# Graph attention: four picked tiles in sixteen, a repair loop over listed misfits, edge keys two tiles at a time

**Trace summary.** One profiled execution on the slowest core, in us unless ns is written; L12 is line 12 of the kernel. 1 busy time (PEld: TensorE's weight loads), 2 busy tenths in 40 slices (PEclk: granted clock), 3 DMA queues, 4 the chain that ended last, 5 costly groups with the idle time before them and its releaser, 6 DMA issues.

```text
span 7055.1 us, 108185 instructions
## 1 busy us (share of the span) xinstructions
PE 4520.0 (64%) x27979; PEld 3168.0 (45%) x27980; DVE 3137.9 (44%) x7560; ACT 1960.1 (28%) x5702; POOL 3280.6 (46%) x3281
## 2 busy tenths in 40 slices
PE   5577479999999688888888888433332333332333
PEld 3344245454454478788787878311111111111122
DVE  8999522121221577777777777321111122121214
ACT  0366320000000355555555555211111111111111
POOL 2487777777777566666666666111111111111110
PEclk9899789999999799999999999655555555555555
DMA  9255489999999455555555555100000000000001
GB/s 363 88 187 192 157 290 335 346 319 339 335 324 358 126 155 154 153 154 153 153 154 153 154 154 154 39 20 20 20 21 19 20 20 20 20 20 20 20 20 31
DMA packets 555648, 1019.27 MB, mean 144 GB/s; under 512 B 328999, under 2 KB 346355, under 8 KB 553672
## 3 DMA queue, kind: packets, MB, share of 16 engines
q1 hardware_dynamic: 391224, 640.83, 27.4%
q0 software_dynamic: 133200, 282.72, 13.7%
q10 hardware_dynamic: 31168, 95.09, 4.1%
HBM read 817.91 MB, written 200.41 MB: 144 GB/s over the span
## 4 chain that ended last, share of the span: by engine, by line
POOL 23%; DVE 21%; DMA 19%; issue 16%; PE 13%; DVEq 2%; ACT 1%; SPq 0%; POOLq 0%; ACTq 0%
POOL records L1032 22%; DMA kv<-kv_table,rec 12%; DMA rec<-records 7%; PE ps L1813 6%; DVE msg L1971 5%; DVE kq L1964 4%; PE ps L1828 4%; DVE kq L1963 3%; PE ps L1789 3%; DVE h L2010 1%; DVE kq L2001 1%; DVE kq L2003 1%; DVE scores L2005 1%; DVE h L1989 1%; ACT msg L1899 1%
## 5 line engine op out<-in xcount | busy, mean ns | idle before, releaser
L1736 POOL DMA_INDIRECT kv<-kv_table,rec x1616 | 1567.4, 970 | 3019.9 <-DMA rec<-records 2259.2
L1032 POOL DMA_INDIRECT records<-recs,pos x1562 | 1621.3, 1038 | 479.2 <-issue 470.7
L1154 PE MATMUL ps<-adj,mh 128*128 128x500 f16 (+1 forms) x6370 | 1308.5, 367 | 8.4 <-DVE mh L1305 7.8
L1154 PEld LDWEIGHTS ps<-adj,mh 128*128 128x128 f16 x6370 | 619.9, 97 | 676.0 <-DVE mh L1305 7.6
L1828 PE MATMUL ps<-msg,ohf 128*128 128x136 f32 x606 | 248.8, 514 | 664.8 <-DVE msg L1971 664.8
L1822 PE MATMUL ps<-identb,oh 128*128 128x128 bf16 x303 | 86.6, 286 | 823.5 <-ACT att L1893 823.5
L2001 DVE TENSOR_TENSOR kq<-kv,ps 128x128 f32<-128x128 f32 x303 | 87.1, 288 | 1032.3 <-DMA kv<-kv_table,rec 1032.3
L1940 DVE TENSOR_TENSOR oh<-iota_b,rec 128x512 bf16<-128x512 bf16 (+1 forms) x707 | 238.2, 337 | 624.5 <-DMA rec<-records 577.3
L1813 PE MATMUL ps<-msg,ohf 128*128 128x136 f32 x3232 | 453.3, 284 | 67.2 <-DVE msg L1971 67.2
L1828 PEld LDWEIGHTS ps<-msg,ohf 128*128 128x128 f32 x606 | 152.1, 312 | 753.9 <-DVE msg L1971 753.9
L1800 PE MATMUL ps<-we,at 128*128 128x128 f32 x3232 | 476.8, 275 | 0.0
(11 more groups left out here) (320 smaller groups left out, 7835.7 us busy)
## 6 DMA issues: line engine op xcount, KB each, us to landing
adj<-adj_full SPq DMA_DIRECT2D x420, 875.0 KB, 6.3
x1t<-kv_table SPq DMA_DIRECT2D x303, 256.0 KB
adj_full<-blk SPq DMA_DIRECT2D x12, 6125.0 KB
records<-deg ACTq DMA_DIRECT2D x1, 56576.0 KB, 171.1
rec<-records SPq DMA_DIRECT2D x404, 136.0 KB
kv<-kv_table,rec POOLq DMA_INDIRECT x1616, 2.7
records<-recs,pos POOLq DMA_INDIRECT x1562
recs<-in_edge_attr ACTq DMA_DIRECT2D x18, 1344.0 KB, 13.5
```

The lines of the kernel that those rows point to most:

```text
L1032: G.indirect_dma_start(out=k.rec_d, out_offset=bass.IndirectOffsetOnAxis(ap=k.pos[:, at:at + 1], axis=0), in_=k.recs[:, q, j, :], in_offse ...
L1154: last = mm(bank, mh[:, part, hi, :], adj[:, c, x * width:(x + 1) * width], start=(hi == 0 and part == 0), stop=True, skip_group_check=True)
L1736: G.indirect_dma_start(out=kv[:, q, j, :], out_offset=None, in_=k.kv_d, in_offset=bass.IndirectOffsetOnAxis(ap=rec[:, q, j, RD:RD + 1].bit ...
```

**Timings so far.**

| what | before |
|---|---|
| time, median of 3 | 7057.97 us (7055.73 to 7063.91) |
| the profiled execution: time, span | 7056.86 us, 7055.1 us |
| mean granted TensorE clock | 0.796 of full speed |
| PE, DVE, ACT, POOL busy | 64%, 44%, 28%, 46% of the span |
| kv gathers by GpSimd | 1,616 |
| chain that ended last, largest shares | POOL 23%, DVE 21%, DMA 19%, issue 16%, PE 13% |

**Computes.**

```python
src = src[_o]; dst = dst[_o]          # _o = argsort(dst)
...
row, col = (edge_index[0], edge_index[1])
Qr = Q[row]
scores = (Qr * K[col]).sum(-1) * inv_sqrt_dk
ef = (edge_attr @ we + be).reshape(-1, H, DK)
scores = scores + (Qr * ef).sum(-1) * inv_sqrt_dk
es = jnp.exp(scores)
denom = jax.ops.segment_sum(es, row, num_segments=n)
w = es / (denom[row] + 1e-08)
msg = w[..., None] * V[col]
out = jax.ops.segment_sum(msg, row, num_segments=n).reshape(n, -1)
return out @ wo + bo
```

**Modification.**

`PICKS` gets the fourth value, so that the first tile of every group is picked by TensorE and a quarter of all tiles is. The repair loop runs once for each misfit: VectorE takes the smallest entry of a list (a tile's own number if it is a misfit, 65,536 more if not), raises it, and writes the number where the engines load it into registers. The edge keys of two tiles, which share a transposed operand, come from one product with 256 columns in place of two with 128.

```diff
-PICKS = (0, 1, 2)
+PICKS = (0, 1, 2, 3)
...
-        total = of(xin, 8)[0:1, :]
+        total, chosen = of(xin, 8)[0:1, :], of(xin, 8)[0:1, :].bitcast(I32)
+        left, hits = (of(xin, len(PICKS) * NQ)[0:1, :].rearrange("p (x q) -> p x q", q=NQ) for _ in range(2))
...
-        AGAIN_DVE = {"started": 1, "marked": 2, "added_key": 3, "multiplied": 4, "scored": 5, "message": 6, "added": 7}
+        AGAIN_DVE = {w: n + 2 for n, w in enumerate(("found", "equal", "removed", "over", "listed", "marked", "added_key", "multiplied", "scored", "message",
+                                                     "added"))}
...
         def again(eng, engine, what):
 
-            most = nc.values_load(k.gb[0:1, LEAD + NPR + 11:LEAD + NPR + 12], engines=(engine,), min_val=0, max_val=NQ)
-            with eng.Fori(0, most) as i:
-                for x, q in enumerate(PICKS):
-                    what(eng.snap(i * R + q), eng.snap(i * len(PICKS) + x))
+            most = nc.values_load(k.gb[0:1, LEAD + NPR + 11:LEAD + NPR + 12], engines=(engine,), min_val=0, max_val=len(PICKS) * NQ)
+            quads = quads_on(engine)
+            with eng.Fori(0, most) as n:
+                what(n, eng.snap(quads + n))
+
+        def group_again(engine):
+            return nc.values_load(chosen[0:1, 0:1], engines=(engine,), min_val=0, max_val=NG - 1,
+                                  skip_runtime_bounds_check_because="the list holds no others")
...
-            def load_again(g, n):
-                by_dve(sp, "started", n)
-                sp.dma_start(rec[:, 0, 0, :], k.rec_d[bass.ds(g * GE, P), :]).then_inc(R_["loaded"], 16)
+            def load_again(n, round_):
+                by_dve(sp, "listed", n)
+                sp.sem_inc(sem("rec_gated"), 1)
+                g = group_again(ENG.SP)
+                sp.dma_start(rec[:, 0, 0, :], k.rec_d[bass.ds(g * GE, P), :]).then_inc(rl[0], 16)
...
-                for j in range(GT):
-                    chosen = q in PICKS and j == 0
-                    last = mm(PS[:, 4 + q % S, j * P:(j + 1) * P], at[:, q % S, j // 2, :], we[:, j % 2, :], start=True, stop=not chosen)
-                    if chosen:
+                pick = q in PICKS
+                for j in range(0, GT, 2):
+                    last = mm(PS[:, 4 + q % S, j * P:(j + 2) * P], at[:, q % S, j // 2, :], we[:, :, :].rearrange("p j d -> p (j d)"),
+                              start=True, stop=not (pick and j == 0), skip_group_check=True)
+                    if pick and j == 0:
                         x = PICKS.index(q)
                         pe.wait_ge(wl[x], 16 * i + 16)
                         for h in range(2):
-                            mm(PS[:, 4 + q % S, 0:P], spot_t[:, q % S, h, :], window[:, x, h, 0:D], start=False, stop=(h == 1))
+                            mm(PS[:, 4 + q % S, 0:P], spot_t[:, q % S, h, :], window[:, x, h, 0:D], start=False, stop=(h == 1), skip_group_check=True)
...
-                act.wait_ge(picked, nth(q, i))
+                act.wait_ge(picked, i * NPICK + (PICKS.index(q) + 1 + NPICK))
...
-            L(V.tensor_reduce(total[:, 0:1], good, AX.X, ALU.add))
-            L(V.tensor_scalar(total[:, 0:1], total[:, 0:1], NG - 0.5, None, ALU.is_lt))
-            V.tensor_tensor(k.gb[0:1, LEAD + NPR + 11:LEAD + NPR + 12], total[:, 0:1], k.gb[0:1, LEAD + NPR + 8:LEAD + NPR + 9], ALU.mult)
+            picks_good = good.rearrange("p (q x) -> p x q", x=R)[:, 0:NPICK, :]
+            for x in PICKS:
+                V.tensor_scalar(hits[:, x, :], row_of[0:1, 0:NQ], 0.5 * R, float(x), ALU.mult, ALU.add)
+            L(V.tensor_reduce(total[:, 0:1], picks_good, AX.XY, ALU.add))
+            L(V.scalar_tensor_tensor(left, picks_good, NONE, hits, ALU.mult, ALU.add))
+            V.tensor_scalar(k.gb[0:1, LEAD + NPR + 11:LEAD + NPR + 12], total[:, 0:1], -1.0, float(NPICK * NQ), ALU.mult, ALU.add)
...
+            first_gathers = v.snap(quads_on(ENG.DVE) * (16 * gathered(0)))
+
+            def score_again(n, round_):
+                V.tensor_reduce(total[:, 2:3], left, AX.XY, ALU.min).then_inc(R_["by_dve"], 1)
+                by_dve(v, "found", n)
+                V.tensor_scalar(hits, left, total[:, 2:3], NONE, ALU.is_equal, ALU.mult).then_inc(R_["by_dve"], 1)
+                by_dve(v, "equal", n)
+                V.tensor_tensor(left, left, hits, ALU.add).then_inc(R_["by_dve"], 1)
+                by_dve(v, "removed", n)
+                V.tensor_scalar(total[:, 3:4], total[:, 2:3], NONE, -NONE, ALU.is_ge, ALU.mult).then_inc(R_["by_dve"], 1)
+                by_dve(v, "over", n)
+                V.tensor_tensor(chosen[0:1, 0:1], total[:, 2:3], total[:, 3:4], ALU.add).then_inc(R_["by_dve"], 1)
+                by_dve(v, "listed", n)
+                v.sem_inc(sem("rec_gated"), 1)
+                g = group_again(ENG.DVE)
                 b = nc.values_load(k.gb[0:1, bass.ds(g * 2 + LEAD, 1)], engines=(ENG.DVE,), min_val=0, max_val=NB - 1,
                                    skip_runtime_bounds_check_because="the program has clamped them")
-                v.wait_ge(R_["loaded"], 16 * n + 16)
+                v.wait_ge(rl[0], round_ * 16 + 16)
                 mark(oh[:, 0, 0:1, :], rec[:, 0, 0:1, RL:RL + 1]).then_inc(R_["by_dve"], 1)
                 by_pe(v, "queried", n)
-                v.wait_ge(R_["gathered"], 16 * n + 16)
+                v.wait_ge(kl[0], first_gathers + (n * 16 + 16))
                 V.tensor_tensor(kq[:, 0, 0, :], kv[:, 0, 0, 0:D], PS[:, 4, 0:P], ALU.add).then_inc(R_["by_dve"], 1)
```

More of the change, by code:

```diff
@@ L1613, in attend @@
         spotted, picked, lifted = sem("spots_turned"), sem("values_picked"), sem("keys_and_values_lifted")
-        NPICK = len(PICKS)
+        NPICK, NONE = len(PICKS), 65536.0
         nth = lambda q, i: i * NPICK + (PICKS.index(q) + 1)
@@ L1625, in attend @@
         gathered = lambda q: GT - (q in PICKS)
-        R_ = {n: sem("again_" + n) for n in ("loaded", "gathered", "by_pe", "by_act", "by_dve")}
+        R_ = {n: sem("again_" + n) for n in ("by_pe", "by_act", "by_dve")}
         AGAIN_PE = {"turned": 1, "queried": 2, "summed": 3}
         AGAIN_ACT = {"packed": 1, "evacuated": 2, "weighed": 3}
-        AGAIN_DVE = {"started": 1, "marked": 2, "added_key": 3, "multiplied": 4, "scored": 5, "message": 6, "added": 7}
+        AGAIN_DVE = {w: n + 2 for n, w in enumerate(("found", "equal", "removed", "over", "listed", "marked", "added_key", "multiplied", "scored", "message",
+                                                     "added"))}
         def by_pe(eng, what, n):
@@ L1637, in by_dve @@
         def by_dve(eng, what, n):
-            eng.wait_ge(R_["by_dve"], n * 6 + AGAIN_DVE[what])
+            eng.wait_ge(R_["by_dve"], n * len(AGAIN_DVE) + AGAIN_DVE[what])
         def quads_on(engine):
@@ L1719, in sp_att @@
                     if q in PICKS:
-                        sp.wait_ge(picked, nth(q, i - 1))
+                        sp.wait_ge(picked, i * NPICK + (PICKS.index(q) + 1))
                         load_window(g, q)
-            def load_again(g, n):
-                by_dve(sp, "started", n)
-                sp.dma_start(rec[:, 0, 0, :], k.rec_d[bass.ds(g * GE, P), :]).then_inc(R_["loaded"], 16)
+            def load_again(n, round_):
[3 more added lines that the diff above has]
+                sp.dma_start(rec[:, 0, 0, :], k.rec_d[bass.ds(g * GE, P), :]).then_inc(rl[0], 16)
             again(sp, ENG.SP, load_again)
@@ L1745, in pool_att, with gather_again @@
                         gather(q, j, kl[q])
-            def gather_again(g, n):
-                g_.wait_ge(R_["loaded"], 16 * n + 16)
+            def gather_again(n, round_):
+                g_.wait_ge(rl[0], round_ * 16 + 16)
                 g_.sem_inc(sem("rec_gated"), 1)
-                gather(0, 0, R_["gathered"])
+                gather(0, 0, kl[0])
             again(g_, ENG.Pool, gather_again)
@@ L1760, in pe_att @@
                 pe.sem_inc(S_[n], AHEAD)
+            pe.sem_inc(picked, NPICK)
             def turn(g, q, i):
@@ L1771, in turn, with round_spots @@
                 last.then_inc(S_["turned"], 1)
-            def turn_spots(g, q, i):
+            def round_spots(g, q, i):
                 if q not in PICKS:
@@ L1814, in sums, with pick_again @@
                 last.then_inc(S_["summed"], 1)
-            steps(pe, ENG.PE, ((turn_spots, 1), (pick_values, 2), (sums, 4), (turn, 0), (query, 1)), query)
-            def pick_again(g, n):
+            steps(pe, ENG.PE, ((round_spots, 1), (pick_values, 2), (sums, 4), (turn, 0), (query, 1)), query)
+            def pick_again(n, round_):
+                by_dve(pe, "marked", n)
+                pe.sem_inc(sem("rec_gated"), 1)
+                g = group_again(ENG.PE)
                 b = nc.values_load(k.gb[0:1, bass.ds(g * 2 + LEAD, 1)], engines=(ENG.PE,), min_val=0, max_val=NB - 1,
                                    skip_runtime_bounds_check_because="the program has clamped them")
-                by_dve(pe, "marked", n)
```

(16 more changed lines are left out.)

**After the run.** The edit saved 35.0% of the run time.

The changed kernel takes 4578.49 us (median of 8 runs, 4575.87 to 4597.01); the kernel before took 7055.97 us beside it (median of 8 runs). The ratio is 0.6496, with a 95% interval of 0.6485 to 0.6508.

What follows compares the result with a forecast made beforehand. Main loop and repair loop were taken to follow one another, the repair's unoverlapped chain all on the path. 7,058 - 2,536 (old repair) + 24 (misfits) + 30 (fourth pick) = 4,576 us, range 4,540 to 4,650 us.

Steps and rivals of the forecast that it cites:

- The price of the old loop: Repair loop: each iteration a chain with nothing overlapped, all on the path to the end; 2,536 us.
- 303 iterations of 8.37 us: Repair loop before the change: 303 is its iteration count, once for every picked tile, not a run's number; 2,536 us.
- The number of misfits: Repair loop after the change: one to four picked tiles leave a window of 256 nodes, likeliest two.
- The price of an iteration: Repair over the list: five small dependent VectorE operations and register loads ahead of the record load; 12 us each, 24 us.
- The fourth pick: Main loop: the short step of 4.72 us becomes as long as the others; 0.3 us times 101 rounds, 30 us more.
- TensorE's wait for the message: Main loop: TensorE, busy 858 of 1,000 us, absorbs the fourth pick in this wait.
- The wide products: Main loop: the wider key products bring nothing to the path, because of TensorE's wait for the message.
- The other side: Order test marks every tile a misfit: 416 tiles at 12 us, 4,992 us, end near 9,540 us; slower given 0.03.

**Why the prediction was right.**

**The main cause.** The kernel before repaired all 303 picked tiles one after the other, though only one needed it; the changed kernel repairs that one. In the profiles the repair went from 2,532.5 us to 13.9 us. With nothing but the list of misfits taken from the change, the kernel took 4,536.9 us, and the kernel before 7,079.1 us beside it: the whole gain and more.

**The price of the old loop: right.** It was read as 303 iterations of 8.37 us, 2,536 us, from the distance of its record loads; the stage measures 2,532.5 us. The 8.37 us are slightly too long, since the 92.06 us that were divided by eleven also hold the last load's own 0.33 us: the twelve starts are 8.34 us apart, and all 303 of them 8.36 us on average. In this loop no tile starts before the one ahead of it is done (only inside an iteration does a gather run beside TensorE's work), so the distance of two equal operations is its price, and all of it is on the path: VectorE was idle for four fifths of the time, and no engine's busy share would have told the cost.

**The number of misfits: in the range, likeliest value off.** The prediction reasoned from the spread of 128 sorted columns that one to four tiles exceed a window of 256, two the likeliest; there is one. Its own figures speak for one rather than two (an estimate): about seven picked tiles of the last block lie one spread below the limit, which about one in six exceeds, and the others 3.6 spreads. In which block the misfit lies no trace shows. The price of an iteration, estimated at 12 us, is 11.74 us in a loop of 416 and 13.9 us for the lone one with the entry to the loop. So 24 us were 13.9 us.

**The fourth pick: right in sign and mechanism, a little small.** It was put at 0.3 us in one step of four, 30 us in all; it is 40.1 us in the profiles, and 41 us between the kernels with three and with four picks that otherwise are equal (4,536.9 and 4,577.8 us, side by side). The loop's period is a cycle of two engines: VectorE's message, then TensorE's pick of values and its sums, then VectorE's addition and, in its own order, the scores and the next message. A pick put on TensorE between message and sums lengthens this cycle. In the step in which nothing was picked the period went from 4.72 to 5.02 us, as forecast. With three picks and the list, this step had the first addition 2.27 us after the message and a key addition of four tiles, 0.68 us long (3015.91, 3018.18 and 3018.39 us). In the changed kernel:

```profile
3005.14 0.68 DVE L1989 TENSOR_TENSOR msg<-kv,msg 128x512 f32<-128x512 f32 x1
...
3007.84 0.30 DVE L2002 TENSOR_TENSOR h<-h,ps 128x136 f32 x1 [1.43 <-PE ps L1823]
3008.06 0.55 DVE L1981 TENSOR_TENSOR kq<-kv,ps 128x384 f32<-128x384 f32 x1
...
3010.17 0.68 DVE L1989 TENSOR_TENSOR msg<-kv,msg 128x512 f32<-128x512 f32 x1
```

The pick delays the addition by 0.43 us and shortens the key addition by 0.13 us, together the 0.3 us. The key addition follows the first addition by 0.21 us in both, so the gather that the pick takes from GpSimd was not what it waited for. One sentence of the prediction fails here: it also had TensorE's wait for the message absorb the fourth pick. That can hold only for the work ahead of this wait; the pick of values stands behind it, and in this step of the changed kernel it starts 0.55 us ahead of the sums (3005.95 and 3006.50 us). Whether it could be moved ahead of the wait was not tried.

The missing 10 us are in another step, which went from 5.02 to 5.12 us: there the key addition starts 0.31 us after the first addition where it started 0.21 us after it. Before:

```profile
3025.58 0.68 DVE L1971 TENSOR_TENSOR msg<-kv,msg 128x512 f32<-128x512 f32 x1
...
3028.28 0.30 DVE L1984 TENSOR_TENSOR h<-h,ps 128x136 f32 x1 [1.68 <-PE ps L1813]
3028.49 0.55 DVE L1963 TENSOR_TENSOR kq<-kv,ps 128x384 f32<-128x384 f32 x1
...
3030.60 0.68 DVE L1971 TENSOR_TENSOR msg<-kv,msg 128x512 f32<-128x512 f32 x1
```

After:

```profile
3015.22 0.68 DVE L1989 TENSOR_TENSOR msg<-kv,msg 128x512 f32<-128x512 f32 x1
...
3017.91 0.30 DVE L2002 TENSOR_TENSOR h<-h,ps 128x136 f32 x1 [1.42 <-PE ps L1823]
3018.22 0.55 DVE L1981 TENSOR_TENSOR kq<-kv,ps 128x384 f32<-128x384 f32 x1
...
3020.34 0.68 DVE L1989 TENSOR_TENSOR msg<-kv,msg 128x512 f32<-128x512 f32 x1
```

It comes with the fourth pick and not with the wide products, since the kernel with four picks and narrow products has the step of 5.12 us too. The engine's own records of waits and register operations show where it lies: ahead of the key addition of this step, a register operation starts 0.19 us after the semaphore wait in front of it (3017.95 and 3018.14 us; 0.19 us is also the median of 100 rounds). In the kernel before, and in another step of the changed kernel (3007.89 and 3007.95 us), it starts 0.07 us after it. TensorE's queries and keys, which it waits for, had been done for more than 2 us. So the 0.1 us pass in VectorE's own stream of instructions; what delays it there stays open.

**The wide products: right, they bring nothing.** They were said to end ahead of TensorE's wait for the message. With the products put back to 128 columns the kernel took 4,577.8 us against 4,578.5 us, and its main loop 2,044.1 us against 2,044.8 us. The wide form saves TensorE 0.03 us a group (0.86 against 0.89 us), which on the path would be 12 us in 404 groups; the loop shows none of it, and TensorE waits some 0.4 to 0.6 us for the message in each step anyway.

**The other side.** That all tiles count as misfits was given as the way to 9,540 us. A kernel that was made to treat all 416 so took 9,451.4 us: the price was sound. The condition did not hold: the changed kernel repairs a single tile, so the order test passes on these inputs.

**How the errors add up.** The sum was 7,058 - 2,536 + 24 + 30 = 4,576 us. The measured terms are -2,532.5, +13.9 and +40.1, which from 7,058 give 4,579.5 us. The new repair was put 10 us too dear and the fourth pick 10 us too cheap, and the old loop 3.5 us too dear. That the median lies within 3 us of the forecast is in part luck: the first two cancel, and the eight runs themselves spread over 21 us.

**What to carry to other kernels.**

A rare case that is handled by a pass over everything, as soon as one item needs it, costs the full pass: handle a list instead, even if an iteration over the list costs more (11.74 us against 8.36 us here), and count from the profile how often the pass ran. Work moved from an engine outside the cycle that sets a loop's period to one in it costs time, whatever the busy shares say: with three picks and the list this kernel took 41 us less than with four. To price one part of a mixed change, find the step that already is without it: the unpicked step of the old loop gave 30 of the 40 us of the fourth pick.

**What the runs showed of the hardware.**

- TensorE's granted clock was 1.00 (2.4 GHz) in the main loop, where it was busy 858 of 1,000 us, and 0.50 (1.2 GHz) in the repair loop, where it was busy 768 of 2,525 us. The Trainium skill, TensorE: Matmul & The Clock Gate, section What's actually happening, says that the throttled state is the default and that activity releases it; the trace agrees. So the mean clock of the page, 0.796 before and 0.96 after, rose because the slow stage went, and is no cause of the gain.
- The profiled execution of the changed kernel (4597.01 us) starts the messages of the main loop at 2471.9 us, that of the kernel with narrow products (4577.1 us) at 2452.2 us, so that the 20 us between them arise before. The first has a tiny copy on GpSimd that took 54.84 us:

```profile
256.57 54.84 POOL L1036 COPY rec_tail<-dl 128x2 int32<-128x2 int32 x1
...
322.92 1.27 POOL L1032 DMA_INDIRECT records<-recs,pos  x1 [9.06 <-DMA recs<-in_edge_attr]
```

In the second the copy took 3.45 us, and the first indirect DMA behind it 41.05 us:

```profile
256.81 3.45 POOL L1036 COPY rec_tail<-dl 128x2 int32<-128x2 int32 x1
...
271.62 41.05 POOL L1032 DMA_INDIRECT records<-recs,pos  x1 [8.28 <-DMA recs<-in_edge_attr]
```

GpSimd stands still for 40 to 50 us in both, at one instruction or another. This explains a part of the 20 us only: the second indirect DMA starts 11.5 us later in the one (324.5 against 313.0 us), the 51st 17.7 us later (407.8 against 390.1 us). What GpSimd stands still for, and what adds the rest, is open.
- Small dependent operations on one partition add up: five on at most 416 elements took 2.0 us, and 0.57 us more passed between the end of the last, which writes the tile's number, and the issue of the DMA that uses it.
